# Long-context attention: value products issued for two units at a time, two units later, with a fourth buffer of probabilities and later combining

## The chip, the cores and the metric

The kernel runs on one core of one Trainium2 chip. A core has TensorE (PE in the profile, its weight loads apart as PEld), VectorE (DVE), ScalarE (ACT), GpSimd (POOL) and SyncE (SP), each with an instruction stream of its own that runs in order; they meet at semaphores. TensorE writes its products to PSUM, from which VectorE and ScalarE read. The metric is the device time of one execution in microseconds; lower is better.

## The reference

The program is twelve residual steps on x of shape (2, 256, 256): four layers of a cross-attention, a self-attention-like block and a feed-forward block. The change touches two of the twelve, the cross-attentions of layers 0 and 1 over the long context of 4096 rows:

```python
# layer 0: x2 = fside (256 rows), memory = ctx_1024 (4096 rows), layer-normed x as x1
q = (x1 @ Wq + bq).reshape(Bn, Nq, H, D).transpose(0, 2, 1, 3)      # H = 16 heads, D = 16
k = x2 @ Wk + bk;  v = x2 @ Wv + bv
k = jnp.concatenate([k, memory_k], axis=1); v = jnp.concatenate([v, memory_v], axis=1)   # 4352 keys
attn = jax.nn.softmax(jnp.einsum('bhqd,bhkd->bhqk', q, k) * scale, axis=-1)
out = jnp.einsum('bhqk,bhkd->bhqd', attn, v)
return out.transpose(0, 2, 1, 3).reshape(Bn, Nq, C) @ Wp + bp

# layer 1: the same with k = ctx @ w_k.T + b_k and v = ctx @ w_v.T + b_v over 4096 keys
score = jnp.einsum('bhqd,bhkd->bhqk', qh, kh) * scale
attn = jax.nn.softmax(score, axis=-1)
out = jnp.einsum('bhqk,bhkd->bhqd', attn, vh)
```

## The kernel before, in words

`cross_attention` handles one layer. For each of the two batch elements it prepares the keys and values and calls `long_attention` (L451), so that function runs four times in the program. One call handles N = 16 heads. The 256 queries of a head stand side by side, and its keys are cut into tiles of 128; four tiles make a *unit*, so that a head has n = 9 units in layer 0 (34 tiles: eight full units and a short one of two tiles) and n = 8 in layer 1 (32 tiles). A call has G = 144 or 128 units, the program 544.

Each unit goes through three kinds of TensorE work:

- **max** (`emit("max", u)`, L513 and L519): scores with the queries as rows, two bf16 products of 512 columns into one slot of `psS`. VectorE reduces the slot to a row maximum (`take`, L583, instruction at L589) and so frees it. The short unit of layer 0 has two products of 256 columns.
- **score** (`emit("score", g)`, also L519): the same scores with the keys as rows and the maximum already subtracted, four bf16 products of 256 columns into one slot of `psS`. ScalarE takes the exponential into a buffer of `probs` (L648) and so frees the slot.
- **values** (`values(u)`, L528, instructions at L531): four f32 products of the probabilities, one for each tile, each into its own 32 partitions of `psO`. In the trace each is two records, so eight a unit.

`psS` has SLOTS = 3 slots of two banks. Units take them in turn by the list `order`, in which a max unit (of the unit g + n + 2) and a score unit (of g) alternate; `free_slot` (L507) makes each wait for the reader of the unit three places before it. For a score unit that is the max unit emitted one step earlier, for a max unit the score unit two steps earlier. The loop on TensorE goes over g: max of g + n + 2, score of g, values of g - 1.

At the end of a head h there is more. VectorE negates the maximum over all units (L595), GpSimd splits it into three bf16 parts (L409 to L412), TensorE turns it (`turn`, L555), VectorE writes it into the queries (`shift`, L599), and the first score unit of the next head waits for that. ScalarE copies the four partial sums out of `psO` (`copy_o`, L625), TensorE adds them up (`combine`, L538). After each fourth head ScalarE copies the result (`copy_numerators`, L631), for which TensorE waits, TensorE spreads the denominators (`sums`, L545), ScalarE copies them (L635), VectorE inverts them (L604) and GpSimd multiplies (L662). Every engine's code is a loop in the same order of g, written by hand; nothing reorders it. SyncE loads the keys of three heads ahead (L499).

Of the kernel before, what the change touches and what calls it, by code (L numbers as in the profile page):

```python
# [106 lines left out]
@contextmanager  # L107
def pool(nc, prefix):
    with ExitStack() as es:
        yield Pool(nc, es, prefix)  # L110
# [304 lines left out]
class LongItem:  # L415
# [31 lines left out]
    def combine(self):  # L447
        return [("comb", self.n % 4)]


def long_attention(nc, K, items, outs, scale, key_loads, next_loads, lead=2):  # L451
# [13 lines left out]
    SLOTS, NP, MR, NR = 3, 3, 4, 2  # L465
# [6 lines left out]
    place = {unit: i for i, unit in enumerate(order)}  # L472
    with pool(nc, f"sta{nc.next_id()}") as p:
# [11 lines left out]
        with stage(nc, "pool_step", "unit_ready", "max_taken", "max_ready", "max_split", "max_turned", "shifted", "probs_ready",  # L485
# [20 lines left out]
            def _(pe):  # L506
# [54 lines left out]
                for g in range(G):  # L561
                    if g + ahead < G:
                        maxima(g + ahead)
                    if g % n == 0:
                        pe.wait_ge(shifted, g // n + 1)
                    if g > n and (g - 2) % n == 0 and (g - 2) // n % GROUP == 0:

                        sums((g - 2) // n // GROUP - 1)
                    emit("score", g)
                    if g >= 1:  # L570
                        h = (g - 1) // n
                        if (g - 1) % n == 0 and h:
                            combine(h - 1)
                        values(g - 1)
                    if (g + 1) % n == 0 and (g + 1) // n < N:
                        turn((g + 1) // n)
                values(G - 1)
# [4 lines left out]
            def _(dve):  # L582
# [26 lines left out]
                for g in range(G):  # L609
                    if g + ahead < G:  # L610
                        take(g + ahead)

                    if g > n and (g - 2) % n == 0 and (g - 2) // n % GROUP == 0:
                        invert((g - 2) // n // GROUP - 1)
                    if (g + 1) % n == 0 and (g + 1) // n < N:
                        shift((g + 1) // n)
# [3 lines left out]
            def _(act):  # L620
# [16 lines left out]
                for g in range(G):  # L637
                    h = (g - 1) // n
                    ends = g >= 1 and (g - 1) % n == 0 and h
                    if ends:  # L640
                        copy_o(h - 1)
                    if g > n and (g - 2) % n == 0 and (g - 2) // n % GROUP == 0:
                        copy_denominators((g - 2) // n // GROUP - 1)
# [6 lines left out]
                    if ends and h % GROUP == 0:  # L650
                        copy_numerators(h // GROUP - 1)
# [1814 lines left out]
```

## Time and profile before

| | |
|---|---|
| median of 3 runs | 3495.92 us (3484.89 to 3496.68) |
| profiled execution, its span | 3489.1 us, 39243 instructions |
| busy, PE / PEld / DVE / ACT / POOL | 2712.3 / 1443.5 / 1822.1 / 1135.2 / 267.7 us |
| mean granted TensorE clock | 0.857 of full |
| max and score products, L519 on PE | 340.9 + 325.6 us busy |
| value products, L531 on PE | 368.4 us busy |

The page is of one execution, whose own time is given by its span, from the first instruction to the last. Of value products up to four run beside each other, each in a quarter of the array's columns, so the busy time of L531 is much less than its 4224 records times their mean of 393 ns. The start of a product's row is the number to use: its length includes the way through the array, and it overlaps with the next. The granted clock of a stretch is 1.00 at 2.4 GHz and 0.50 at 1.2 GHz. In the timeline, the bracket at a row's end gives the idle time of that engine before it, and what ended it.

### The profile page before, as it was taken

Reading aid. Unit: us, or ns where it says so; the run is one execution under the profiler, and the core shown is the slowest. Engines: PE = TensorE matmul, PEld = TensorE weight load, DVE = VectorE, ACT = ScalarE, POOL = GpSimd, SP = SyncE. Lnnn points to the kernel's source line nnn. Section 1 sums busy time; section 2 is a strip of 40 time slices with the busy share of each in tenths; the row PEclk is TensorE's granted clock in tenths of the full one; section 3 lists DMA queues with packets and bytes.
Section 4 is the critical chain, followed back from the end, with each engine's and each line's share of the span. In section 5 each row is a group of like instructions: output and inputs, shape, how many; then the busy total and the mean of one; then the engine's idle time right before and its main releaser. Section 6 shows DMA issues by size and latency. Waiting matters only on the chain. (4 is left out here: it accounts for less than half of the span.)

```text
span 3489.1 us, 39243 instructions
## 1 busy us (share of the span) xinstructions
PE 2712.3 (78%) x14640; PEld 1443.5 (41%) x14640; DVE 1822.1 (52%) x2678; ACT 1135.2 (33%) x1615; POOL 267.7 (8%) x653
## 2 busy tenths in 40 slices
PE   3799599858999967998798499575873769758577
PEld 2233233324555553445343265232223646525246
DVE  5676477444111146774676576353996223226443
ACT  2456366412111113663466155122221214212120
POOL 2000100001000000000000044020000000002010
PEclk8899599978999988999899666787776979879798
DMA  4642544151222126431632000230100330170600
GB/s 158 135 60 41 134 84 60 23 114 37 73 72 72 36 85 158 64 50 45 142 60 35 23 10 1 67 48 1 49 0 24 121 129 28 47 137 1 134 0 7
DMA packets 113858, 223.75 MB, mean 64 GB/s; under 512 B 12077, under 2 KB 90669, under 8 KB 102701
## 3 DMA queue, kind: packets, MB, share of 16 engines
q1 hardware_dynamic: 109940, 206.91, 26.1%
q10 hardware_dynamic: 3750, 14.55, 1.1%
q8 instruction: 111, 1.82, 0.2%
q14 instruction: 57, 0.47, 0.0%
HBM read 185.40 MB, written 36.01 MB: 63 GB/s over the span
## 5 line engine op out<-in xcount | busy, mean ns | idle before, releaser
L589 DVE TENSOR_REDUCE sta_parts<-sta_psS 128x1 f32<-128x1024 f32 x544 | 643.8, 1190 | 251.0 <-PE sta_psS L519 242.4
L648 ACT ACTIVATE sta_probs<-sta_psS 128x1024 f32<-128x1024 f32 x544 | 543.0, 998 | 424.6 <-PE sta_psS L519 421.7
L519 PE MATMUL sta_psS<-L_xattna_kst,L_xattn_qS 99*128 99x512 bf16 x1088 | 340.9, 400 | 65.6 <-DMA L_xattna_kst<-ones_rows 61.2
L531 PE MATMUL sta_psO<-sta_probs,L_xattn_V 128*32 128x256 f32 x4224 | 368.4, 393 | 13.2 <-ACT sta_num L631 10.6
L519 PE MATMUL sta_psS<-L_xattn_qS,L_xattna_kst 99*128 99x256 bf16 x2112 | 325.6, 276 | 23.0 <-DVE L_xattn_qS L599 13.1
L519 PEld LDWEIGHTS sta_psS<-L_xattn_qS,L_xattna_kst 99*128 99x128 bf16 x2112 | 189.6, 98 | 200.2 <-DVE sta_parts L589 81.7
L519 PEld LDWEIGHTS sta_psS<-L_xattna_kst,L_xattn_qS 99*128 99x128 bf16 x1088 | 65.1, 99 | 286.2 <-issue 190.7
L1289 DVE TENSOR_TENSOR l0f_hT<-exp_psG,l0f_gel 128x512 f32<-128x512 f32 x72 | 49.8, 691 | 204.5 <-PE exp_psG L1258 204.5
L531 PEld LDWEIGHTS sta_psO<-sta_probs,L_xattn_V 128*32 128x32 f32 x4224 | 95.9, 108 | 133.3 <-issue 90.0
L792 DVE TENSOR_REDUCE sht_neg<-sht_psS 128x4 f32<-128x1024 f32 x64 | 78.2, 1224 | 117.6 <-PE sht_psS L736 116.1
L736 PE MATMUL sht_psS<-top_masks,top_ident 128*128 128x512 bf16 x192 | 78.5, 409 | 78.2 <-PEq L59 72.8
L199 ACT ACT_TABLE_LOAD x14 | 18.0, 1283 | 368.0 <-PEq L59 368.0
L1274 ACT ACTIVATE l0f_gel<-exp_psA 128x512 f32<-128x512 f32 x72 | 43.0, 597 | 275.1 <-PE exp_psA L1255 275.1
L1854 PE MATMUL l2t_psY<-l2t_hc,top_consts_weights 128*128 128x512 f32 x128 | 94.4, 855 | 29.0 <-DVE l2t_hc L1890 29.0
L409 POOL CAST sht_split<-sht_neg 128x4 bf16<-128x4 f32 x64 | 12.3, 193 | 1218.2 <-DVE sht_neg L792 1161.5
L843 ACT ACTIVATE sht_probs<-sht_psS 128x1024 f32<-128x1024 f32 x64 | 65.5, 1023 | 101.9 <-PE sht_psS L736 101.0
L409 POOL CAST sta_split<-sta_neg 128x2 bf16<-128x2 f32 x64 | 12.1, 188 | 1100.3 <-DVE sta_neg L595 608.4
L1255 PE MATMUL exp_psA<-l0f_xnT,grp_W 128*128 128x512 f32 x160 | 77.5, 607 | 10.1 <-PEq L78 6.3
L1861 ACT ACTIVATE l2t_decay<-l2s_delta,l2s_A 128x512 f32<-128x512 f32 x64 | 46.0, 721 | 109.9 <-DVE l2t_h L1886 109.9
L1886 DVE TENSOR_TENSOR_SCAN l2t_h<-l2t_decay,l2t_u 128x256 f32<-128x256 f32 x128 | 80.7, 672 | 0.0
L1294 DVE SCALAR_TENSOR_TENSOR top_X<-exp_psY,l0f_here,top_X 128x256 f32<-128x256 f32 x36 | 17.4, 484 | 114.5 <-PE exp_psY L1265 114.5
L1258 PE MATMUL exp_psG<-l0f_xnT,grp_W 128*128 128x512 f32 x160 | 75.6, 595 | 0.0
(557 smaller groups left out, 4446.8 us busy)
## 6 DMA issues: line engine op xcount, KB each, us to landing
L_xattna_kst<-L_xattn_keys SPq DMA_DIRECT2D x192, 136.0 KB
L_xattn_keys<-prt_parts SPq DMA_DIRECT2D x64, 384.0 KB, 2.6
L_xattna_kst<-L_xattn_keys SPq DMA_DIRECT2D x192, 128.0 KB
L_xattn_cx<-in_ctx SPq DMA_DIRECT2D x20, 1024.0 KB, 16.3
grp_W<-in_W SPq DMA_DIRECT2D x15, 1024.0 KB, 7.1
l0f_W<-in_W SPq DMA_DIRECT2D x12, 1024.0 KB, 7.1
grp_W<-in_M SPq DMA_DIRECT2D x10, 1024.0 KB, 7.0
l2f_W<-in_M SPq DMA_DIRECT2D x8, 1024.0 KB, 6.0
```

The lines of the kernel that those rows point to most:

```text
L519: last = nc.tensor.matmul(psS[:, at % SLOTS, col:col + rhs.shape[1]], lhsT, rhs, start=True, stop=True)
L531: last = nc.tensor.matmul(psO[32 * group:32 * group + 32, 0, :], v, probs[:, u % NP, col:col + T], start=first, stop=final)
L589: nc.vector.tensor_reduce(into(parts[:, u // n % 2]), view(src), AX.X, ALU.max).then_inc(max_taken, 1)
L648: nc.scalar.activation(probs[:, g % NP, 0:cols], psS[:, place["score", g] % SLOTS, 0:cols], ACT.Exp, scale=scale).then_inc(probs_ready, 1)
L736: last = nc.tensor.matmul(psS[:, at % SLOTS, col:col + rhs.shape[-1]], lhsT, rhs, start=first, stop=final)
L792: nc.vector.tensor_reduce(neg[:, u % 2, :], psS[:, place["max", u] % SLOTS, :].rearrange("p (i n) -> p i n", n=T), AX.X, ALU.max, negate=T ...
L843: nc.scalar.activation(probs[:, u % NP, :], psS[:, place["score", u] % SLOTS, :], ACT.Exp, scale=scale).then_inc(probs_ready, 1)
L1255: last = nc.tensor.matmul(psA[:, m % 2, :], W1[i][:, k, s], xnT[:, k, :], start=k == 0, stop=k == KC - 1)
L1258: last = nc.tensor.matmul(psG[:, m % 2, :], W2[i][:, k, s], xnT[:, k, :], start=k == 0, stop=k == KC - 1)
L1289: nc.vector.tensor_tensor(hT[:, f, :], psG[:, m % 2, :], gel[:, m % 2, :], ALU.mult).then_inc(hidden_ready, 1)
L1854: nc.tensor.matmul(psY[:, m, :], K["ident"], hc[:, i % 3, :], start=s == 0, stop=s == NS - 1).then_inc(summed, 1)
L1886: nc.vector.tensor_tensor_scan(h[:, i % 2, c], decay[:, i % 3, c], u[:, i % 2, c], 0.0, ALU.mult, ALU.add).then_inc(states_ready, 1)
```

## The change

On TensorE the values of unit g - 1 no longer follow the score of g. `pair_due(g)` says what follows it: where the unit g - 2 has an odd place in its head, the values of g - 3 and g - 2; where it is the last of a head with nine units, its values alone; otherwise nothing. So in a head of eight units four scores of eight are followed by a pair; in a head of nine, four by a pair and one by the short unit. `combine` goes from one step after the head's end to three, the copy of the partial sums on ScalarE to two, `sums`, `copy_denominators` and `invert` from two to four. `probs` has four buffers and not three. The number of slots of `psS`, their order, and all instructions' shapes stay.

```diff
-    SLOTS, NP, MR, NR = 3, 3, 4, 2
+    SLOTS, NP, MR, NR = 3, 4, 4, 2
...
+    def pair_due(g):
+        last = g - 2
+        if last < 0 or last >= G:
+            return []
+        s = last % n
+        return [last - 1, last] if s % 2 else ([last] if s == n - 1 else [])
+
+    def follows(g, steps):
+        return (g - steps) // n - 1 if g - steps >= n and (g - steps) % n == 0 else None
...
@@ TensorE, in the loop over g
-                    if g > n and (g - 2) % n == 0 and (g - 2) // n % GROUP == 0:
-                        sums((g - 2) // n // GROUP - 1)
+                    h = follows(g, 4)
+                    if h is not None and (h + 1) % GROUP == 0:
+                        sums(h // GROUP)
                     emit("score", g)
-                    if g >= 1:
-                        h = (g - 1) // n
-                        if (g - 1) % n == 0 and h:
-                            combine(h - 1)
-                        values(g - 1)
+                    if pair_due(g):
+                        h = follows(g, 3)
+                        if h is not None:
+                            combine(h)
+                        for u in pair_due(g):
+                            values(u)
                     if (g + 1) % n == 0 and (g + 1) // n < N:
                         turn((g + 1) // n)
-                values(G - 1)
+                for g in range(G, G + 2):
+                    for u in pair_due(g):
+                        values(u)
...
@@ VectorE
-                    if g > n and (g - 2) % n == 0 and (g - 2) // n % GROUP == 0:
-                        invert((g - 2) // n // GROUP - 1)
+                    h = follows(g, 4)
+                    if h is not None and (h + 1) % GROUP == 0:
+                        invert(h // GROUP)
...
@@ ScalarE
-                    h = (g - 1) // n
-                    ends = g >= 1 and (g - 1) % n == 0 and h
-                    if ends:
-                        copy_o(h - 1)
-                    if g > n and (g - 2) % n == 0 and (g - 2) // n % GROUP == 0:
-                        copy_denominators((g - 2) // n // GROUP - 1)
+                    h = follows(g, 2)
+                    if h is not None:
+                        copy_o(h)
+                    h = follows(g, 4)
+                    if h is not None and (h + 1) % GROUP == 0:
+                        copy_denominators(h // GROUP)
...
-                    if ends and h % GROUP == 0:
-                        copy_numerators(h // GROUP - 1)
+                    h = follows(g, 3)
+                    if h is not None and (h + 1) % GROUP == 0:
+                        copy_numerators(h // GROUP)
```

The first place is TensorE's order in the middle of the first head of layer 0. `sta_psS` is written by a max unit where the weights are queries (`sta_psS<-L_xattna_kst,L_xattn_qS`, 512 columns) and by a score unit where they are keys (256 columns); `sta_psO` by value products; the bracket names the semaphore that the row waits for. Before:

```order
L519 MATMUL sta_psS<-L_xattna_kst,L_xattn_qS 128x512 [waits probs_ready_729]
L519 MATMUL sta_psS<-L_xattna_kst,L_xattn_qS 128x512
L519 MATMUL sta_psS<-L_xattn_qS,L_xattna_kst 128x256 [waits max_taken_729]
L519 MATMUL sta_psS<-L_xattn_qS,L_xattna_kst 128x256 x3
L531 MATMUL sta_psO<-sta_probs,L_xattn_V 32x256 [waits probs_ready_729]
L531 MATMUL sta_psO<-sta_probs,L_xattn_V 32x256 x3
L519 MATMUL sta_psS<-L_xattna_kst,L_xattn_qS 128x512 [waits probs_ready_729]
L519 MATMUL sta_psS<-L_xattna_kst,L_xattn_qS 128x512
L519 MATMUL sta_psS<-L_xattn_qS,L_xattna_kst 128x256 [waits max_taken_729]
L519 MATMUL sta_psS<-L_xattn_qS,L_xattna_kst 128x256 x3
L531 MATMUL sta_psO<-sta_probs,L_xattn_V 32x256 [waits probs_ready_729]
L531 MATMUL sta_psO<-sta_probs,L_xattn_V 32x256 x3
```

And now:

```order
L532 MATMUL sta_psS<-L_xattna_kst,L_xattn_qS 128x512 [waits probs_ready_729]
L532 MATMUL sta_psS<-L_xattna_kst,L_xattn_qS 128x512
L532 MATMUL sta_psS<-L_xattn_qS,L_xattna_kst 128x256 [waits max_taken_729]
L532 MATMUL sta_psS<-L_xattn_qS,L_xattna_kst 128x256 x3
L532 MATMUL sta_psS<-L_xattna_kst,L_xattn_qS 128x512 [waits probs_ready_729]
L532 MATMUL sta_psS<-L_xattna_kst,L_xattn_qS 128x512
L532 MATMUL sta_psS<-L_xattn_qS,L_xattna_kst 128x256 [waits max_taken_729]
L532 MATMUL sta_psS<-L_xattn_qS,L_xattna_kst 128x256 x3
L544 MATMUL sta_psO<-sta_probs,L_xattn_V 32x256 [waits probs_ready_729]
L544 MATMUL sta_psO<-sta_probs,L_xattn_V 32x256 x3
```

Of two steps, the first now has no value products behind its score unit; the second has those of two units. The second score unit waits for `max_taken` of a max unit that stands one score unit and one max unit before it, and no value products are between.

The second place is TensorE's order at the end of the first head of layer 0, from the score unit of the short unit (a row of two products with 256 columns in all) over the turning of the maximum into `sta_psM` to the next head's first score unit, which also waits for `shifted`. Before:

```order
L519 MATMUL sta_psS<-L_xattna_kst,L_xattn_qS 128x512 [waits probs_ready_729]
L519 MATMUL sta_psS<-L_xattna_kst,L_xattn_qS 128x512
L519 MATMUL sta_psS<-L_xattn_qS,L_xattna_kst 128x256 [waits max_taken_729]
L519 MATMUL sta_psS<-L_xattn_qS,L_xattna_kst 128x256
L531 MATMUL sta_psO<-sta_probs,L_xattn_V 32x256 [waits probs_ready_729]
L531 MATMUL sta_psO<-sta_probs,L_xattn_V 32x256 x3
L555 MATMUL sta_psM<-top_ident,sta_split 3x128 [waits shifted_729,max_split_729]
L555 MATMUL sta_psM<-top_ident,sta_split 3x128
L519 MATMUL sta_psS<-L_xattna_kst,L_xattn_qS 128x512 [waits probs_ready_729]
L519 MATMUL sta_psS<-L_xattna_kst,L_xattn_qS 128x512
L519 MATMUL sta_psS<-L_xattn_qS,L_xattna_kst 128x256 [waits max_taken_729,shifted_729]
L519 MATMUL sta_psS<-L_xattn_qS,L_xattna_kst 128x256 x3
```

And now:

```order
L532 MATMUL sta_psS<-L_xattna_kst,L_xattn_qS 128x512 [waits probs_ready_729]
L532 MATMUL sta_psS<-L_xattna_kst,L_xattn_qS 128x512
L532 MATMUL sta_psS<-L_xattn_qS,L_xattna_kst 128x256 [waits max_taken_729]
L532 MATMUL sta_psS<-L_xattn_qS,L_xattna_kst 128x256
L568 MATMUL sta_psM<-top_ident,sta_split 3x128 [waits shifted_729,max_split_729]
L568 MATMUL sta_psM<-top_ident,sta_split 3x128
L532 MATMUL sta_psS<-L_xattna_kst,L_xattn_qS 128x512 [waits probs_ready_729]
L532 MATMUL sta_psS<-L_xattna_kst,L_xattn_qS 128x512
L532 MATMUL sta_psS<-L_xattn_qS,L_xattna_kst 128x256 [waits max_taken_729,shifted_729]
L532 MATMUL sta_psS<-L_xattn_qS,L_xattna_kst 128x256 x3
L544 MATMUL sta_psO<-sta_probs,L_xattn_V 32x256 [waits probs_ready_729]
L544 MATMUL sta_psO<-sta_probs,L_xattn_V 32x256 x3
```

Before, value products stood between the short score unit and the turning; now the turning follows at once, and the full pair of the old head's last full units comes after the new head's first score unit.

## Rows read from the trace of the kernel before

**Rows 1.** Windows: stretch, length, busy PE PEld DVE ACT POOL, granted clock, DMA
```profile
103.76:358.48 254.72, 241.13 (x1992) 95.60 (x1992) 180.59 (x179) 147.04 (x167) 14.54 (x67) 0.96 0.39 68
...
1357.93:1588.84 230.91, 218.87 (x1864) 88.92 (x1864) 169.56 (x163) 137.48 (x151) 14.53 (x67) 0.97 0.41 71
```

**Rows 2.** The page's costliest groups: two readers of the score slots
```profile
L589 DVE TENSOR_REDUCE sta_parts<-sta_psS 128x1 f32<-128x1024 f32 x544 | 643.8, 1190 | 251.0 <-PE sta_psS L519 242.4
L648 ACT ACTIVATE sta_probs<-sta_psS 128x1024 f32<-128x1024 f32 x544 | 543.0, 998 | 424.6 <-PE sta_psS L519 421.7
```

**Rows 3.** The source view of L589, the reductions on VectorE
```profile
L589 DVE TENSOR_REDUCE sta_parts<-sta_psS x544: 678/1224/1226, 104.8 to 1894.7; 128x1 f32<-128x1024 f32 x182
```

**Rows 4.** Timeline (start, length, engine, instruction, idle before), steady units, layer 1
```profile
1792.73 0.60 PE L519 MATMUL sta_psS<-L_xattna_kst,L_xattn_qS 99*128 99x512 bf16 x2
...
1793.37 1.22 DVE L589 TENSOR_REDUCE sta_parts<-sta_psS 128x1 f32<-128x1024 f32 x1 [0.73 <-PE sta_psS L519]
...
1794.27 0.60 PE L519 MATMUL sta_psS<-L_xattna_kst,L_xattn_qS 99*128 99x512 bf16 x2
1794.65 0.38 PEld L519 LDWEIGHTS sta_psS<-L_xattn_qS,L_xattna_kst 99*128 99x128 bf16 x4 [0.27 <-DVE sta_parts L589]
1794.71 0.60 PE L519 MATMUL sta_psS<-L_xattn_qS,L_xattna_kst 99*128 99x256 bf16 x4
...
1795.24 0.64 PE L531 MATMUL sta_psO<-sta_probs,L_xattn_V 128*32 128x256 f32 x8
...
1795.81 0.61 PE L519 MATMUL sta_psS<-L_xattna_kst,L_xattn_qS 99*128 99x512 bf16 x2
```

**Rows 5.** Timeline, where a combining product and the next value products meet
```profile
1819.80 0.60 PE L519 MATMUL sta_psS<-L_xattn_qS,L_xattna_kst 99*128 99x256 bf16 x4
...
1820.33 0.40 PE L538 MATMUL sta_psO<-sta_OT,top_consts_weights 128*32 128x256 f32 x1
...
1821.31 0.60 PE L519 MATMUL sta_psS<-L_xattna_kst,L_xattn_qS 99*128 99x512 bf16 x2
```

**Rows 6.** Timeline, PE waiting for a reduction that a reciprocal has delayed
```profile
1810.52 0.61 PE L519 MATMUL sta_psS<-L_xattna_kst,L_xattn_qS 99*128 99x512 bf16 x2
...
1811.66 0.61 PE L519 MATMUL sta_psS<-L_xattn_qS,L_xattna_kst 99*128 99x256 bf16 x4 [0.53 <-DVE sta_parts L589]
```

**Rows 7.** Timeline, the change of head in layer 1
```profile
1801.89 0.27 PE L555 MATMUL sta_psM<-top_ident,sta_split 128*3 128x128 bf16 x2
...
1802.10 0.60 PE L519 MATMUL sta_psS<-L_xattna_kst,L_xattn_qS 99*128 99x512 bf16 x2
1802.34 0.43 DVE L599 CAST L_xattn_qS<-sta_psM 3x256 bf16<-3x256 f32 x1
1802.81 1.22 DVE L589 TENSOR_REDUCE sta_parts<-sta_psS 128x1 f32<-128x1024 f32 x1
...
1802.83 0.61 PE L519 MATMUL sta_psS<-L_xattn_qS,L_xattna_kst 99*128 99x256 bf16 x4
```

**Rows 8.** Timeline, the short unit and the change of head in layer 0
```profile
310.51 0.39 PE L519 MATMUL sta_psS<-L_xattna_kst,L_xattn_qS 99*128 99x256 bf16 x2
...
310.89 0.61 PE L519 MATMUL sta_psS<-L_xattn_qS,L_xattna_kst 99*128 99x256 bf16 x4
...
314.78 0.28 PE L555 MATMUL sta_psM<-top_ident,sta_split 128*3 128x128 bf16 x2
...
315.93 0.28 PE L519 MATMUL sta_psS<-L_xattn_qS,L_xattna_kst 99*128 99x256 bf16 x1 [0.35 <-DVE L_xattn_qS L599]
```

**Rows 9.** Timeline, PE alone, the next changes of head in both layers
```profile
329.43 0.28 PE L555 MATMUL sta_psM<-top_ident,sta_split 128*3 128x128 bf16 x2
...
1817.31 0.28 PE L555 MATMUL sta_psM<-top_ident,sta_split 128*3 128x128 bf16 x2
...
1830.48 0.28 PE L555 MATMUL sta_psM<-top_ident,sta_split 128*3 128x128 bf16 x2
```

**Rows 10.** Windows, a stretch of short attention
```profile
764.00:822.00 58.00, 50.47 (x375) 26.43 (x373) 41.44 (x51) 21.53 (x32) 16.41 (x62) 1.00 0.06 19
```

## The prediction

> **What bounds the kernel now.** I read the page first (shares, then the costliest groups), then the windows of the four long-attention calls, then the timeline of single units, and last the changes of head. The two calls whose windows are shown last 254.7 us (layer 0) and 230.9 us (layer 1), and TensorE is busy for 241.1 and 218.9 of them, at a granted clock of 0.96 and 0.97 [rows 1]; the reader is to see that PE is nearly full there, while VectorE and ScalarE, which read the score slots, each wait for it, 251.0 and 424.6 us in all [rows 2]. So PE's own order sets the pace, and what saves PE time saves time, as long as no wait takes its place.
>
> How near such a wait is, only single units tell. In the steady part of layer 1 a unit takes 1.54 us on PE (1794.27 to 1795.81): max to score 0.44, score to values 0.53, values to the next max 0.57 [rows 4]. In the same rows stands the chain of the slot: a max unit starts at 1792.73, its reduction at 1793.37, 0.64 later, it takes 1.22, and at 1794.65, 1.92 after the max unit's start, the weights of the score unit that takes over the slot are loaded; the row names the reduction as what they waited for. Its products start at 1794.71, 0.06 later, when the preceding max unit lets them. So PE and the slot chain are within 0.06 us of each other: now the wait costs nothing, and there is no room left. That PE does stop when the reduction is late can be seen where a reciprocal has held VectorE up: there max to score takes 1.14 us and not 0.44, with 0.53 us of idle PE before it [rows 6].
>
> **The change, what PE saves.** Value products behind value products need no change between whole-array and quarter-array work. No row shows two units of values in a row; the nearest is a combining product directly followed by a unit of values, where the same quarter of the array takes two products one after the other: 0.98 us from 1820.33 to 1821.31 [rows 5]. Two units of values ask for the same depth in all four quarters, so I take 0.98 for the pair. The bounds: 2 x 0.57 = 1.14 above (nothing saved by being neighbours), and below 0.98 - 0.13 = 0.85, if the change back to the whole array (0.57 less twice the 0.22 that a half of max to score takes, 0.13) cost nothing. The score unit without values behind it takes 0.43 to 0.44 and not 0.53 [rows 4, 7]. A pair of units on PE alone is then 0.44 + 0.43 + 0.44 + 0.53 + 0.98 = 2.82 us against 2 x 1.54 = 3.08: 0.26 saved.
>
> **What it adds.** Call a step a max unit and a score unit. The second score unit of a pair takes the slot of the first one's max unit. Before, a unit of values stood between. Now from that max unit to the score unit there are only 0.44 + 0.43 + 0.44 = 1.31 us of PE work, and the chain of the slot needs 1.92 [rows 4]. PE stops for 0.61 us. What is queued behind it is the pair of values and everything later, for PE runs in order; so each such pair costs 1.92 + 0.53 + 0.98 = 3.43 us, 0.35 more than before. The other slots are not late: the max unit after the pair needs an exponential that started about 0.7 us after a score unit now 3 us old, and the first score unit after the pair needs the second max unit, whose reduction starts at 1.86 and ends at 3.08, with its release at 3.14 against 3.87 at which PE comes to it.
>
> The fourth buffer of probabilities costs nothing: the exponential of g needs the values of g - 4, which stand before the score of g in PE's order. The copy of the partial sums now comes one step before the combining product, so that wait does not grow. The wait of PE for the copied result at each fourth head stays between the combining product and the next values. The keys' transfers wait for a score unit whose order is the same.
>
> **A head of layer 1** (eight units, 13.17 us from one turning to the next, 1817.31 to 1830.48 [rows 9]). Three of its four pairs pay the full 0.35. The fourth stands at the change of head. From the turning to the first score unit it is 0.94 us (1801.89 to 1802.83), set by the shift on VectorE, and that stays. But the max unit in between starts at 0.21 and its reduction only at 0.92, behind the shift, ends at 2.14, and frees the slot at 2.20 for the second score unit, to which PE comes at 0.94 + 0.43 + 0.44 = 1.81 [rows 7]. That wait of 0.39 less the 0.26 is +0.13. Together 3 x 0.35 + 0.13 = +1.18 us a head.
>
> **A head of layer 0** (nine units, 14.65 us, 314.78 to 329.43 [rows 8, 9]). Its four pairs save 4 x 0.26 = 1.04 on PE. Two of them pay 0.61. For the third, the max unit in question is the short one, whose reduction takes 0.68 [rows 3] and not 1.22; it starts 0.43 after its max unit, so the slot is free at 0.43 + 0.68 + 0.06 = 1.17 and PE is there at 0.22 + 0.43 + 0.44 = 1.09: 0.08 of waiting. The change of head is worse: a max unit, the short score unit (0.22), the turning (0.21), a max unit and the first score unit of the next head follow each other with no values between. VectorE must reduce the first of these (0.64 to 1.86), then do the shift (0.43) and release (0.06), 2.35 us; PE would be there at 0.44 + 0.22 + 0.21 + 0.44 = 1.31. It waits 1.04. Sum of waits 2 x 0.61 + 0.08 + 1.04 = 2.34. Before, there were two: 1.15 - 0.65 = 0.50 from the turning to the score unit, and 0.38 - 0.22 = 0.16 behind the short max unit [rows 8]. So the head costs 2.34 - 0.66 - 1.04 = +0.64 us.
>
> **The sum.** In each of the four calls the last head has no max units left, so 14 heads pay: 28 x 1.18 + 28 x 0.64 = 51.0 us. At each fourth head, three times a call, the spreading product (about 0.44) fills most of one wait, while the reciprocal on VectorE, now behind one more reduction, delays a later slot further than the 0.53 of [rows 6]; I take 0.3 less for each of these 12, -3.6 us, an estimate. In the last head PE gives back 0.16 a pair where ScalarE's 1.02 us a unit takes over (2 x 1.10 now, 2 x 1.02 then), about -0.6 a call, -2.4. That leaves +45 us. Against the profiled execution this is 3489.1 + 45 = 3534 us of span; the median of the runs stands 6.8 us above that span, and I put the same 45 on it: 3495.9 + 45 = 3541 us, 1.3% slower. By calls: layer 0 from about 255 to about 262, layer 1 from about 231 to about 246.
>
> With the upper bound for a pair of values, 0.16 more on each of 256 pairs, it is +41: 3582. With the lower, 0.13 less, it is -33: 3508. In both the sign stays.
>
> **Rivals.** One: it comes out faster. The place is the second score unit of each pair; if its slot were free when PE comes, each of 256 pairs would save 0.26 us and the heads' other waits stay: -67 us, 3429. It decides at 1.57 us (1.31 + 0.26) from a max unit's start to the release of its slot: below that a pair gains, above it loses. For it speaks that VectorE is idle for 251.0 us and PE is the full engine; against it that 0.64 + 1.22 + 0.06 is a chain of latency, not of load, and the row shows 1.92. It would take a part of the reduction hidden behind earlier work, which no row shows.
>
> Two: no change within the measurement. If the three full waits of a layer 1 head shrank as the one behind the short unit does in layer 0, to 0.26 each, and the two of layer 0 as well, the pairs would break even and 28 x (0.13 - 0.06) - 6 = -4 us be left: 3492. For it speaks that waits absorb each other, as at the fourth head; against, that in the steady part nothing else stops PE from which the time could be taken.
>
> Three: the values in pairs cost 1.14 us, since neighbours gain nothing: 3582, the upper bound above. For it speaks that each unit's second half starts only when the first is through; against it the 0.98 of [rows 5].
>
> Four: the granted clock falls. A wait of 0.61 shows as some 0.44 us of idle PE, since in [rows 6] 1.14 - 0.44 = 0.70 of waiting shows as 0.53. So in the steady part PE is busy for 2.99 of each 3.43 us, 87%, after 95% in the windows before [rows 1]. A stretch of short attention shows 50.47 of 58.00 us busy, also 87%, at a clock of 1.00 [rows 10], and that is why I count nothing for it. If a tenth of the four calls' 972 us (twice 254.7 and 230.9, roughly) went to 1.2 GHz, its work would take twice as long: about +97, 3638. The Trainium skill, page TensorE: Matmul & The Clock Gate, section "A second HAM failure mode: psum-queue depth-cycling", tells of a kernel whose short idle times between groups of products, while it cycles through PSUM slots, made the clock swing between its two levels. By that rule this change is of the dangerous kind, and the time is that of rival four; by the row it holds the full clock, and the time is 3541.
>
> **How the numbers follow.** The forecast's mechanism 0.79, with its own range 3508 to 3582; rival one 0.06, two 0.06, three 0.05, four 0.03. Slower by over 0.5% (17 us, about what a measurement of this kernel can tell from no change) is then 0.88, within it 0.06, faster 0.06. Outside 3508 to 3582 lie one, two and four, 0.15, and little of the rest, so that range stays.
>
> **What would show it.** Right: in the timeline of the second score unit of each pair, 1.92 us from the max unit before the last one's start, with some 0.4 us of PE idle before it that a reduction ended; between them no values; the pair of values 0.98 to the next max unit; in layer 0 a wait of about 1 us for the shift after each turning; PE's idle time ended by reductions up by some 60 us (0.44 for each of the 3 + 2 full waits in a head of layer 1 and one of layer 0, 28 times); busy time of L589 and L648 unchanged; clock 0.96 in the four windows. Wrong: second score units that start 1.31 after that max unit; turnings still 13.17 and 14.65 us apart or closer; a clock below 0.9 in the windows; or new waits of ScalarE for used probabilities.

## The result

The changed kernel takes 3535.39 us (median of 4 runs, 3529.73 to 3542.44), the kernel before 3495.6 us in the same comparison: a ratio of 1.0124, with a 95% interval of 1.0103 to 1.0146. It is 40 us slower, and a ratio of 1 lies outside the interval; the forecast was 45, at 3541. The profiled execution's span is 3527.9 us, against 3489.1.

The windows view of the four long-attention calls in the changed kernel (stretch, length, busy us of PE, PEld, DVE, ACT and POOL, granted clock, DMA share, GB/s), which answers to [rows 1]:

```profile
103.23:366.76 263.53, 230.14 (x1992) 103.76 (x1992) 177.97 (x179) 145.34 (x167) 14.54 (x67) 0.97 0.37 66
427.92:691.43 263.51, 229.72 (x1992) 103.61 (x1992) 177.89 (x179) 145.33 (x167) 14.55 (x67) 0.97 0.37 66
1373.69:1618.13 244.44, 212.94 (x1864) 98.28 (x1864) 164.57 (x163) 137.72 (x151) 14.52 (x67) 0.97 0.39 67
1710.17:1955.01 244.84, 214.84 (x1864) 98.68 (x1864) 164.61 (x163) 137.71 (x151) 14.52 (x67) 0.96 0.38 66
```

The calls of layer 0 last 263.5 us, before 254.7 in [rows 1]; those of layer 1 244.4 and 244.8, before 230.9. PE is *less* busy, by 11 us in the first call, 230.1 for 241.1: the pairs do save PE time. The granted clock of a call is 0.97 or 0.96, as before. From the page of the changed kernel, the clock in 40 slices and the costliest groups:

```profile
PEclk8899699978999988999899756787675979879798
...
L606 DVE TENSOR_REDUCE sta_parts<-sta_psS 128x1 f32<-128x1024 f32 x544 | 629.5, 1188 | 299.1 <-PE sta_psS L532 295.0
L666 ACT ACTIVATE sta_probs<-sta_psS 128x1024 f32<-128x1024 f32 x544 | 538.6, 998 | 466.7 <-PE sta_psS L532 464.5
L532 PE MATMUL sta_psS<-L_xattn_qS,L_xattna_kst 99*128 99x256 bf16 x2112 | 324.8, 277 | 102.2 <-DVE sta_parts L606 75.4
L532 PE MATMUL sta_psS<-L_xattna_kst,L_xattn_qS 99*128 99x512 bf16 x1088 | 336.8, 396 | 69.5 <-DMA L_xattna_kst<-ones_rows 62.3
L544 PE MATMUL sta_psO<-sta_probs,L_xattn_V 128*32 128x256 f32 x4224 | 313.1, 385 | 11.1 <-ACT sta_num L649 10.7
...
L532 PEld LDWEIGHTS sta_psS<-L_xattn_qS,L_xattna_kst 99*128 99x128 bf16 x2112 | 183.3, 99 | 308.4 <-DVE sta_parts L606 187.0
```

And the score units' products on the page of the kernel before:

```profile
L519 PE MATMUL sta_psS<-L_xattn_qS,L_xattna_kst 99*128 99x256 bf16 x2112 | 325.6, 276 | 23.0 <-DVE L_xattn_qS L599 13.1
```

VectorE and ScalarE, which read the slots, have the same mean per instruction and wait longer than in [rows 2] (299.1 for 251.0, 466.7 for 424.6). The value products' busy time fell to 313.1 us. The new time is in the score units: 102.2 us of idle PE before them, where it was 23.0, and 75.4 of it ended by a reduction (L606). Over all products on the score slots, reductions end 82.1 us of PE's idle time and 9.6 before. So neither reader's load became the bound, and PE's did not grow; what became it is the way round from one to the other.

A pair in layer 1, from the timeline of the changed kernel:

```profile
1863.20 0.60 PE L532 MATMUL sta_psS<-L_xattna_kst,L_xattn_qS 99*128 99x512 bf16 x2
...
1863.64 0.60 PE L532 MATMUL sta_psS<-L_xattn_qS,L_xattna_kst 99*128 99x256 bf16 x4
1863.85 2.36 DVE L606 TENSOR_REDUCE sta_parts<-sta_psS 128x1 f32<-128x1024 f32 x2 [1.52 <-PE sta_psS L532]
...
1864.08 0.59 PE L532 MATMUL sta_psS<-L_xattna_kst,L_xattn_qS 99*128 99x512 bf16 x2
...
1865.12 0.33 PEld L532 LDWEIGHTS sta_psS<-L_xattn_qS,L_xattna_kst 99*128 99x128 bf16 x4 [0.94 <-DVE sta_parts L606]
1865.13 0.61 PE L532 MATMUL sta_psS<-L_xattn_qS,L_xattna_kst 99*128 99x256 bf16 x4 [0.45 <-DVE sta_parts L606]
...
1865.67 1.07 PE L544 MATMUL sta_psO<-sta_probs,L_xattn_V 128*32 128x256 f32 x16
...
1866.67 0.60 PE L532 MATMUL sta_psS<-L_xattna_kst,L_xattn_qS 99*128 99x512 bf16 x2
```

The first max unit starts at 1863.20. Its reduction starts at 1863.85 (a row of two, 2.36 us; the reduction in question is the first of them). At 1865.12 the weights of the second score unit are loaded, 1.92 us after that max unit, and PE has been idle for 0.45. PE's own work up to there, max to score to max 0.44 + 0.44, and 0.44 more, would have brought it there at 1864.52. Behind it the two units of values take 1.00 us (1865.67 to 1866.67). From max unit to max unit the pair is 3.47 us; it was 3.08 in two steps of [rows 4].

The change of head in layer 0, from the timeline of the changed kernel:

```profile
303.50 1.07 PE L544 MATMUL sta_psO<-sta_probs,L_xattn_V 128*32 128x256 f32 x16
...
304.51 0.60 PE L532 MATMUL sta_psS<-L_xattna_kst,L_xattn_qS 99*128 99x512 bf16 x2
...
304.95 0.38 PE L532 MATMUL sta_psS<-L_xattn_qS,L_xattna_kst 99*128 99x256 bf16 x2
...
305.15 1.23 DVE L606 TENSOR_REDUCE sta_parts<-sta_psS 128x1 f32<-128x1024 f32 x1 [0.84 <-PE sta_psS L532]
305.26 0.27 PE L568 MATMUL sta_psM<-top_ident,sta_split 128*3 128x128 bf16 x2
...
305.46 0.61 PE L532 MATMUL sta_psS<-L_xattna_kst,L_xattn_qS 99*128 99x512 bf16 x2
...
306.40 0.43 DVE L616 CAST L_xattn_qS<-sta_psM 3x256 bf16<-3x256 f32 x1
...
306.89 0.61 PE L532 MATMUL sta_psS<-L_xattn_qS,L_xattna_kst 99*128 99x256 bf16 x4 [0.82 <-DVE L_xattn_qS L616]
...
307.43 0.85 PE L544 MATMUL sta_psO<-sta_probs,L_xattn_V 128*32 128x256 f32 x12
```

The short score unit (304.95), the turning (305.26) and the next max unit follow each other, and then PE stands for 0.82 us of idle time until the shift on VectorE (306.40), which had the reduction of the max unit of 304.51 before it (305.15 to 306.38). From that max unit to the score unit are 2.38 us. The starts of neighbouring turnings, from PE's timeline of the changed kernel, first two of layer 0, then two of layer 1:

```profile
289.73 0.27 PE L568 MATMUL sta_psM<-top_ident,sta_split 128*3 128x128 bf16 x2
...
305.26 0.27 PE L568 MATMUL sta_psM<-top_ident,sta_split 128*3 128x128 bf16 x2
...
1855.64 0.28 PE L568 MATMUL sta_psM<-top_ident,sta_split 128*3 128x128 bf16 x2
...
1870.04 0.28 PE L568 MATMUL sta_psM<-top_ident,sta_split 128*3 128x128 bf16 x2
```

A head of layer 0 takes 15.53 us, one of layer 1 14.40, against 14.65 and 13.17 [rows 8, 9].

### The profile page after: what moved, and what is told of

It is laid out like the page before. It is cut to its first block and busy times, and to the rows that moved or that the text cites. A ratio compares the mean times of both kernels' runs of the same rounds, so it can differ in the third digit from the quotient of the medians.

```text
span 3527.9 us, 39209 instructions
## 1 busy us (share of the span) xinstructions
PE 2664.2 (76%) x14610; PEld 1475.2 (42%) x14640; DVE 1807.3 (51%) x2678; ACT 1132.3 (32%) x1615; POOL 267.6 (8%) x653
## 5 line engine op out<-in xcount | busy, mean ns | idle before, releaser
L606 DVE TENSOR_REDUCE sta_parts<-sta_psS 128x1 f32<-128x1024 f32 x544 | 629.5, 1188 | 299.1 <-PE sta_psS L532 295.0
L666 ACT ACTIVATE sta_probs<-sta_psS 128x1024 f32<-128x1024 f32 x544 | 538.6, 998 | 466.7 <-PE sta_psS L532 464.5
L532 PE MATMUL sta_psS<-L_xattn_qS,L_xattna_kst 99*128 99x256 bf16 x2112 | 324.8, 277 | 102.2 <-DVE sta_parts L606 75.4
L544 PE MATMUL sta_psO<-sta_probs,L_xattn_V 128*32 128x256 f32 x4224 | 313.1, 385 | 11.1 <-ACT sta_num L649 10.7
L544 PEld LDWEIGHTS sta_psO<-sta_probs,L_xattn_V 128*32 128x32 f32 x4224 | 121.8, 109 | 118.5 <-issue 39.4
L532 PEld LDWEIGHTS sta_psS<-L_xattna_kst,L_xattn_qS 99*128 99x128 bf16 x1088 | 82.7, 100 | 204.8 <-issue 85.0
L1277 PE MATMUL exp_psG<-l0f_xnT,grp_W 128*128 128x512 f32 x160 | 75.4, 593 | 0.0
L250 PE MATMUL gem_banks<-3f_L_ffn_experts_weights,l3f_hT 128*128 128x256 f32 x288 | 65.2, 391 | 12.5 <-PEq L59 12.5
```

The source lines that it names most:

```text
L250: last = nc.tensor.matmul(view(n), *term, start=i == 0, stop=i == len(terms) - 1)
L532: last = nc.tensor.matmul(psS[:, at % SLOTS, col:col + rhs.shape[1]], lhsT, rhs, start=True, stop=True)
L544: last = nc.tensor.matmul(psO[32 * group:32 * group + 32, 0, :], v, probs[:, u % NP, col:col + T], start=first, stop=final)
L606: nc.vector.tensor_reduce(into(parts[:, u // n % 2]), view(src), AX.X, ALU.max).then_inc(max_taken, 1)
L666: nc.scalar.activation(probs[:, g % NP, 0:cols], psS[:, place["score", g] % SLOTS, 0:cols], ACT.Exp, scale=scale).then_inc(probs_ready, 1)
L1277: last = nc.tensor.matmul(psG[:, m % 2, :], W2[i][:, k, s], xnT[:, k, :], start=k == 0, stop=k == KC - 1)
```

## The experiments

Each ratio is to runs of the kernel before that were taken together with the run: their median was 3490.2 us for e1 to e4, 3489.6 for e5, e6, e8 and e9, and 3489.8 for e10 to e12. "Head" below is the distance of two turnings in PE's timeline, in the profile of that run, away from the fourth heads and the first and last. "The four calls" is the sum of their lengths there, each from its first max product to the end of its last spreading product: 972.4 us in the kernel before, 1016.3 in the changed kernel.

**The delay without the pairs.**

```diff
         s = last % n
-        return [last - 1, last] if s % 2 else ([last] if s == n - 1 else [])
+        return [last]
```

(with the combining product, `sums`, `invert` and the two copies one step earlier than in the changed kernel, as the order then asks)

> The values of unit g - 2, one unit at a time, after the score of g; four buffers of probabilities, the copy of the partial sums, the combining product, the copy of the result and the spreading product each moved later as one-unit delay asks. So the delay without the pairs. Theory (what costs is the missing values between a max unit and the score unit that takes its slot): a unit of values stands in each step again, no wait on the reduction, heads at 14.65 and 13.17 us as before, time within 0.3% of before, 3485 to 3500. Rival A (the delay or the fourth buffer costs, through the exponentials' buffers or the head's end): most of the +40 us is here too, 3515 to 3540.

Measured: 3484.15 us, ratio 0.9981 (0.9971 to 0.9991); heads 14.65 and 13.17. The fourth buffer, the delay and the later combining cost nothing; they even gain a little, 6.7 us in the four calls, at the first head and in layer 0's fourth heads among others (16.73 us; the same head takes 16.89 before). Rival A of that text has fallen. All of the loss is in the pairing.

**The pairs with a shorter reduction, and its control.** The maximum is taken over half of each full unit's columns; the other half of its keys is left out of it.

```diff
-            return mms, (lambda ps: ps, lambda parts: parts[:, t, c:c + 1])
+            return mms, (lambda ps: ps[:, 0:512], lambda parts: parts[:, t, c:c + 1])
```

> The changed kernel with the row maximum taken over half of each full max unit's columns (512 of 1024), so the maximum used is over half of the keys. The reduction then takes about 0.68 us instead of 1.22. Theory: the slot is free 0.64 + 0.68 + 0.06 = 1.38 us after the max unit, against 1.31 at which PE comes: 0.07 of waiting instead of 0.61. Heads of layer 1 near 12.4 us, of layer 0 near 13.8; time 3430, and 35 to 40 us under the same cut in the kernel before. Rival A (pairs are slow in themselves, or ScalarE, probabilities or the clock hold PE): it stays above the kernel before with the same cut.

> The kernel before with the same cut: the row maximum over half of each full max unit's columns. Control for the run above. Theory: in the steady part a unit is set by PE's 1.54 us, so heads of layer 1 stay at 13.17; only the waits at the head's end and at the reciprocal shrink, 3465 to 3480. Rival A gives the same here. Rival B (VectorE's load, not the slot chain, sets both kernels): heads of layer 1 fall here too, by over 0.5 us.

Measured: with pairs 3406.96 us (ratio 0.9763, 0.9747 to 0.978), without 3441.68 (0.9855, 0.9838 to 0.9873). With the same shorter reduction in both, the pairs are 35 us *faster*; with the whole reduction they were 40 us slower. Both medians lie below the expected times (3430, and 3465 to 3480), the difference just under the expected "35 to 40". The calls' first heads, the fourth heads and layer 0's heads gained more than I had counted: in the control layer 0's heads went from 14.65 to 14.13 us and its fourth heads from 16.89 to 15.66. The reduction in the run with pairs, from the source view:

```profile
L606 DVE TENSOR_REDUCE sta_parts<-sta_psS x544: 627/691/694, 105.8 to 1813.2; 128x1 f32<-128x512 f32 x182
```

and one pair of it, from the timeline:

```profile
1459.78 0.61 PE L532 MATMUL sta_psS<-L_xattna_kst,L_xattn_qS 99*128 99x512 bf16 x2
...
1460.23 0.60 PE L532 MATMUL sta_psS<-L_xattn_qS,L_xattna_kst 99*128 99x256 bf16 x4
...
1460.66 0.59 PE L532 MATMUL sta_psS<-L_xattna_kst,L_xattn_qS 99*128 99x512 bf16 x2
...
1461.17 0.61 PE L532 MATMUL sta_psS<-L_xattn_qS,L_xattna_kst 99*128 99x256 bf16 x4
```

From the first max unit (1459.78) to the score unit that takes its slot (1461.17) are 1.39 us, where 0.64 + 0.69 + 0.06 = 1.39 is the chain of the slot. Heads of layer 1 take 12.34 us with pairs and 13.03 without. The latter is 0.14 under 13.17, not the over 0.5 that a bound by VectorE's load would have given (eight reductions a head, each 0.53 us shorter, are 4.2 us less of it).

**A dose between.** The same line with 768 columns in the changed kernel.

> The changed kernel with the row maximum over 768 of the 1024 columns of each full max unit, so it is used over three quarters of the keys. The reduction then takes about 0.96 us. Theory (slot chain against PE): released 0.64 + 0.96 + 0.06 = 1.66 us after the max unit, 0.35 of waiting instead of 0.61 and 0.08 with half the columns. Heads of layer 1 between the 12.34 of half and the 14.40 of the whole, at 13.3 to 13.4; of layer 0 near 14.7; time 3470 to 3485, just under the kernel before. Rival B (VectorE's load): the head's time would not be linear in the wait of single units.

Measured: 3468.13 us, ratio 0.9933 (0.9918 to 0.9947), just under the expected 3470 to 3485; heads 14.73 and 13.33, as expected. One pair, from the timeline:

```profile
1443.62 0.60 PE L532 MATMUL sta_psS<-L_xattna_kst,L_xattn_qS 99*128 99x512 bf16 x2
...
1444.49 0.59 PE L532 MATMUL sta_psS<-L_xattna_kst,L_xattn_qS 99*128 99x512 bf16 x2
...
1445.28 0.61 PE L532 MATMUL sta_psS<-L_xattn_qS,L_xattna_kst 99*128 99x256 bf16 x4 [0.19 <-DVE sta_parts L606]
```

The chain is 0.64 + 0.96 + 0.06 = 1.66 us, the score unit starts 1.66 after the max unit (1443.62 to 1445.28), and 0.19 of idle PE is left. With three reductions (0.69, 0.96, 1.22 us) the heads of layer 1 take 12.34, 13.33 and 14.40 us. Three full waits and the one at the change of head should grow by 4 x 0.27 = 1.08 and 4 x 0.26 = 1.04 us (by a little less in the first, where the slot at the change of head was free); they did by 0.99 and 1.07. So PE pays for a wait one to one, within 0.05 us a head. This run has no control of its own: what the kernel before would take with 768 columns was not measured.

**The same pairs at another place.** The pair stands between the max and the score unit of its step.

```diff
-                    emit("score", g)
                     if pair_due(g):
                         ...
                         for u in pair_due(g):
                             values(u)
+                    emit("score", g)
```

(with the wait for the shift inside `emit`, and on ScalarE the copy of the result ahead of that step's exponential)

> The changed kernel with the pair of values (and the combining product) one block earlier, between the max and the score unit of the same step; the copy of the result moves ahead of that step's exponential. All else the same. Theory: the score unit behind the pair now has 0.44 + 0.44 + 0.5 + 1.0 us of PE work since the max unit whose slot it takes, so no wait there; instead the second max unit after it takes the slot of that score unit and waits for ScalarE: 0.70 + 1.02 + 0.06 = 1.78 us instead of 1.31. So 0.47 of waiting and not 0.61 in a pair: heads of layer 1 about 13.6, of layer 0 about 15.0, time 3505 to 3515, waits on ScalarE's exponentials where those on the reductions were. Rival A (pairs cost in themselves): stays near 3535.

Measured: 3512.46 us, ratio 1.0065 (1.0048 to 1.0082), within the expected 3505 to 3515; heads 15.32 and 13.71, each longer than the 15.0 and 13.6 expected. From the timeline:

```profile
1524.62 0.61 PE L534 MATMUL sta_psS<-L_xattn_qS,L_xattna_kst 99*128 99x256 bf16 x4
...
1525.07 0.59 PE L534 MATMUL sta_psS<-L_xattna_kst,L_xattn_qS 99*128 99x512 bf16 x2
...
1525.50 0.60 PE L534 MATMUL sta_psS<-L_xattn_qS,L_xattna_kst 99*128 99x256 bf16 x4
...
1526.41 0.60 PE L534 MATMUL sta_psS<-L_xattna_kst,L_xattn_qS 99*128 99x512 bf16 x2 [0.31 <-ACT sta_probs L669]
...
1526.94 1.07 PE L546 MATMUL sta_psO<-sta_probs,L_xattn_V 128*32 128x256 f32 x16
...
1527.95 0.61 PE L534 MATMUL sta_psS<-L_xattn_qS,L_xattna_kst 99*128 99x256 bf16 x4
...
1528.39 0.59 PE L534 MATMUL sta_psS<-L_xattna_kst,L_xattn_qS 99*128 99x512 bf16 x2
```

Now the score unit of 1525.50 runs 0.43 after its max unit, without a wait. The wait has moved to the max unit of 1526.41, 0.91 us after the score unit before it (0.44 of its own), and the trace names ScalarE's exponential: it takes the slot of the score unit of 1524.62, 1.79 us before, where 1.78 was expected. A pair is 3.32 us from max unit to max unit (1525.07 to 1528.39), between 3.08 and 3.47. So the loss depends on which reader's chain must fit without values between, and not on the pair as such. With three slots and four score and max units between two pairs, one of these units always has to do without the values' time.

**The turning of the maximum one step earlier**, ahead of the last max unit of a head and, on VectorE, ahead of its reduction.

```diff
                 for g in range(G):
+                    if (g + 1) % n == 0 and (g + 1) // n < N:
+                        turn((g + 1) // n)          # on VectorE: shift(...) at the same place
                     if g + ahead < G:
                         maxima(g + ahead)
...
-                    if (g + 1) % n == 0 and (g + 1) // n < N:
-                        turn((g + 1) // n)
```

> The kernel before, with the turning of the maximum at the start of the last step of a head (ahead of its max unit) instead of at its end, and the shift on VectorE ahead of that step's reduction. Theory: the wait of the next head's first score unit for the shift goes, for the shift is no longer behind a reduction: some 0.3 us on each of 60 changes of head, -16 to -18 us, near 3474 if the kernel before is at 3490. Rival C (the slot chain takes the time up again, since the shift now delays the reduction): no change.

> The changed kernel with the same early turning. Theory: the full waits on the reductions stay, one of them in layer 1 grows from 0.39 to 0.61; the waits at the change of head shrink: about -0.1 us a head in layer 1 and -0.3 in layer 0, -10 to -14 us under the changed kernel, 3515 to 3525. Rival D (most of the loss is at the change of head and not in the steady pairs): it comes down to the kernel before.

Measured: in the kernel before 3479.39 us, ratio 0.997 (0.9958 to 0.9982), heads 14.44 and about 13.14; in the changed kernel 3529.82, 1.0113 (1.0099 to 1.0128), heads 15.26 and 14.28. Both times miss their range (near 3474, and 3515 to 3525). In the kernel before, layer 0's heads gain 0.21 us of the 0.3 counted and layer 1's only 0.03. In the changed kernel the heads gain 0.27 and 0.12, about as expected, but layer 1's fourth heads and the calls' last ones lose. Why layer 1 gains so little in the first of the two is shown by a weight load of the turning, from its timeline:

```profile
1496.78 0.09 PEld L555 LDWEIGHTS sta_psM<-top_ident,sta_split 128*3 128x3 bf16 x2 [0.57 <-POOL sta_split L412]
```

It waits for GpSimd's last step of the split. In the changed kernel one turning in four in layer 1 waits for it longer, 0.71 us of idle PE, since there the split itself starts late, behind a reduction that a reciprocal has held up:

```profile
1510.77 0.28 PE L568 MATMUL sta_psM<-top_ident,sta_split 128*3 128x128 bf16 x2 [0.71 <-POOL sta_split L412]
```

and the fourth heads of layer 1 take 16.92 us where they took 16.09. Rival D has fallen: with the turning earlier, the changed kernel is still 1.1% slower than the kernel before. In layer 1 three steady pairs at 0.39 each, 1.17, are nearly all of what a head lost (1.23).

**What to keep.** Single values two units later, the early turning, and after each fourth head the first unit of values held back a step, so that the wait for the copied result moves to the spreading product; then, apart and together, three max units ahead (`lead=3`), and one pair a head in layer 0, at the short unit:

```diff
+        if n == 9 and g % n in (6, 7):
+            return [last - 1, last] if g % n == 7 else []
         return [last]
```

> Values one unit at a time, two units later, with the early turning, and after each fourth head the first unit of values held back one step to stand beside the second, so that the wait for the copied result moves to the spreading product. Theory: the early turning's -16, -7 of the delay as in the run of it alone, and per fourth head about 0.3 of the 0.89 wait and the 0.24 of a pair, 12 times, -6: about 3460 if the kernel before is at 3490. Rival C: as the delay alone, 3484.

> The single late values with the early turning, as in the run e9, and max units three and not two units ahead of a head's need (lead 3). Theory: in layer 1 the early turning gained only 0.03 us a head, since it now waited for GpSimd's split of the maximum; with one more unit ahead the split is done, some 0.15 us on each of 30 heads of layer 1, -3 to -5 us under e9's 3469. Rival C (the slot chain takes it up): as e9.

> As in the run e9, but in layer 0 one pair of values a head, at the only place where the max unit whose slot is needed is the short one: no values after the score of unit 6, those of two units after that of unit 7. Theory (a pair gains 0.24 us where the slot is free, loses where it is not): 0.24 less 0.08 on each of 30 heads of layer 0, -5 us under e9: heads 14.3 instead of 14.44. Rival A (pairs cost in themselves): heads of 14.44 or longer.

> Both together: lead 3, and one pair a head in layer 0 at the short unit, which now is one step earlier. Theory: the sum of the two, -8 to -10 us under e9, near 3460. Rival C: as e9.

Measured:

| run | us | ratio, 95% interval | head, layer 0 / 1 | the four calls |
|---|---|---|---|---|
| single, late, early turning (e9) | 3468.61 | 0.9935, 0.9922 to 0.9948 | 14.44 / about 13.14 | 945.8 |
| e9, lead 3 (e10) | 3460.52 | 0.9921, 0.9909 to 0.9934 | 14.44 / 12.96 | 942.6 |
| e9, one pair a head in layer 0 (e11) | 3451.98 | 0.9902, 0.9886 to 0.9917 | 14.13 / about 13.14 | 935.2 |
| all of it (e12) | 3451.00 | 0.9891, 0.9876 to 0.9906 | 14.20 / 12.96 | 935.0 |

e9 missed its 3460: the early turning was counted at 16 us, and alone in the kernel before it took 8.9 off the four calls, while the fourth heads gained more than counted (layer 1: 15.41 to 14.20 us). e10, e11 and e12 came out faster than expected (3464 to 3466, about 3464, and near 3460). Of e11's gain over e9 not all is the pair's: the spans of the profiled executions differ by 18.8 us, of which 10.6 are in the four calls; the rest lies outside them, where no edit was made. One pair a head, at the one place where the slot's chain is short, gains 0.31 us on each head of layer 0. From the timeline of e11:

```profile
198.28 0.39 PE L534 MATMUL sta_psS<-L_xattna_kst,L_xattn_qS 99*128 99x256 bf16 x2
...
198.67 0.61 PE L534 MATMUL sta_psS<-L_xattn_qS,L_xattna_kst 99*128 99x256 bf16 x4
...
199.11 0.59 PE L534 MATMUL sta_psS<-L_xattna_kst,L_xattn_qS 99*128 99x512 bf16 x2
...
199.55 0.60 PE L534 MATMUL sta_psS<-L_xattn_qS,L_xattna_kst 99*128 99x256 bf16 x4
...
200.08 1.07 PE L546 MATMUL sta_psO<-sta_probs,L_xattn_V 128*32 128x256 f32 x16
...
200.98 0.27 PE L571 MATMUL sta_psM<-top_ident,sta_split 128*3 128x128 bf16 x2
```

The max unit of 198.28 is the short one. The score unit of 199.55, which takes its slot, starts 1.27 us after it with no idle PE, since the chain of that slot is only about 0.43 + 0.68 + 0.06 = 1.17; the pair of 200.08 lasts 0.90 to the turning. So nothing is taken off the pair's saving, where I had expected 0.08 to be: from the score unit of 198.67 to the turning it is 2.31 us, in e9 2.56, and the first score unit of the next head comes 0.69 us after its max unit and not 0.76. The same pair in the changed kernel, next to full max units, cost 0.39. The last kernel is 1.1% faster than the one before and 84 us faster than the changed one; e12 and e11 overlap, and their calls take 935.0 and 935.2 us: lead 3 shortens layer 1's heads and lengthens layer 0's (14.20 for 14.13), so on top of the short pair it adds nothing that can be seen.

## Why the prediction was right, and where its sizes were off

The mechanism held: in the steady pairs, behind the short unit and at layer 0's change of head the waits came where they were named, and near their size. At layer 1's change of head they were shared out otherwise (below). The second score unit of a pair starts 1.92 us after the max unit, as forecast, with 0.45 us of idle PE before it (forecast "some 0.4"). The idle time of PE that reductions end grew by 72.5 us (82.1 for 9.6), where some 60 were forecast. The clock stayed, as the row of short attention [rows 10] said: a busy share of 87% (230.14 / 263.53 in the first call) at 0.97, and in the steady part of that call, from 150 to 340 us, 87% (165.54 / 190.00) at 1.00. The Trainium skill, page TensorE: Matmul & The Clock Gate, section "A second HAM failure mode: psum-queue depth-cycling", describes a swing of the clock between its two levels; this kernel's trace does not show it, with idle times of 0.45 us every 3.47 us at a granted clock of 1.00, and rival four fell with it. Rival one's point of balance, 1.57 us, agrees with the doses: 1.39 gains, 1.92 loses, and at 1.66 the heads are 0.16 (layer 1) and 0.08 us (layer 0) longer than 13.17 and 14.65, which are heads with the whole reduction.

The terms:

- *A head of layer 1*: +1.18 forecast, +1.23 measured. A full pair took 3.47 us and not 3.43, for the pair of values took 1.00 us and not the 0.98 from [rows 5], and hundredths came from its other terms. At the change of head the shift was forecast to stay 0.94 us behind the turning and to hold up the next reduction. It did neither, as the rows of the turning of 1855.64 show:

```profile
1855.95 0.43 DVE L616 CAST L_xattn_qS<-sta_psM 3x256 bf16<-3x256 f32 x1 [0.69 <-PE sta_psM L568]
1856.44 0.33 PEld L532 LDWEIGHTS sta_psS<-L_xattn_qS,L_xattna_kst 99*128 99x128 bf16 x4 [0.48 <-DVE L_xattn_qS L616]
...
1857.78 0.61 PE L532 MATMUL sta_psS<-L_xattn_qS,L_xattna_kst 99*128 99x256 bf16 x4 [0.29 <-DVE sta_parts L606]
```

  The first score unit comes 0.80 us after the turning, VectorE having been free before the shift, and the second then waits 0.45 and not 0.39. To that second unit it is 2.14 us, forecast 0.94 + 0.43 + 0.44 + 0.39 = 2.20; these two errors nearly cancel each other.
- *A head of layer 0*: +0.64 forecast, +0.88 measured. This is the term that was mis-sized. The waits were about right, 2.28 us a head (2 x 0.61, 0.07, and 2.38 less 1.39 of own work, 0.99) where 2.34 was forecast. What failed is PE's own saving, forecast at 4 x 0.26 = 1.04 us: it is 15.53 - 2.28 = 13.25 us of own work after 14.65 - 0.67 = 13.98, so 0.73. Three things make it up. I counted the removed values before the turning at 0.57, where before the change they took 0.48 up to it. I put the short score unit at 0.22 up to the turning, and it takes 0.31 (304.95 to 305.26); this 0.09 lies in the stretch that VectorE bounds, 2.38 us long (forecast 2.35), so it shortens the wait there and does not lengthen the head. The rest is the four pairs, 0.02 more for the values of each and some hundredths in their score units.
- *The fourth heads*: I took 0.3 less for each. In layer 0 they grew by 0.62 (17.51 for 16.89), 0.26 less than the others; in layer 1 by 0.68 (16.09 for 15.41), 0.55 less.
- *First and last heads*: forecast -0.6 a call. In layer 0 more came: the first interval fell from 16.36 to 15.08 us. As the run with the delay alone also has a shorter one (15.69), part of it is the delay. In layer 1's first call it did not fall (14.65 to 14.97).
- *By calls*: forecast layer 0 about 262 and layer 1 about 246, measured 263.5 and 244.4 to 244.8. That the sum comes so close, the four calls grew by 43.9 us and 45 was forecast, is in part luck: the ordinary heads cost more than forecast, and the fourth heads and layer 0's first heads less. The span grew by 38.8 us; the other 5 are outside the four calls, where nothing was changed, and that part of the profiles lies between 2512 and 2522 us in all these runs, without a pattern that follows the change. The 5 us between the forecast of 45 and the measured 40 are no more than that.

Nothing of rival three (values at 1.14) is left, with 1.00 measured; rival two fell with the dose run, where a wait is paid one to one and does not shrink by itself.

## What to carry to other kernels

Grouping work on the full engine saves its switches but takes away the time that covered another engine's round trip: before grouping, measure from the producer's start to the slot's release (here 0.64 + 1.22 + 0.06 us) and compare it with the producer's own work between the two uses of the slot after the change. Two numbers within a few hundredths of each other, as here 1.92 and 1.98 before the change, mean that the engine which looks like the only bound is one of two, and that idle time on the reader says nothing against it. Where the chain is shorter, as at the short unit, group there and only there.

## What was not expected

- The turning, three output partitions wide, behaves like the value products in the switch between whole array and quarters: 0.31 us from a short score unit to it, as from that unit to values (313.99 to 314.30 before the change), and 0.48 from values to it, for 0.57 to a max unit.
- GpSimd's split of the maximum, four steps of about 0.2 us each and 1.00 us in all (1495.73 to 1496.73 in e6), held up no steady head before the change, and became the limit as soon as the turning moved one step ahead: 0.71 us of idle PE at one change of head in four in the changed kernel; in e9's order a third max unit ahead gave it the time (heads of layer 1 from 13.14 to 12.96 us).
- Under a shorter reduction the call's first head gained most: from 15.08 us in the changed kernel to 11.87 with half the columns, in the first call.
